# One square-root buffer for the gates, and earlier loads for the first tile and the FFN

## The diff under test

The square-root buffer tb is one instead of one for each set, and Square waits for its last reader. With the room thus freed the buffers are laid out anew: the weight slabs of the gates lie where tb of the first set lay, the constant rows and ld_W lie behind the gates' sets, and the first tile's x (its first four blocks in the slabs' place, as the slabs are done with) and the FFN weights go to the first set. The rows are loaded in one DMA after the loads of x in phase 2, and halved there. SyncE issues the FFN weights four at a time after the scan of the last panel but one, then two by two. VectorE forms the first signs among the first tile's y, and GpSimd takes the first two rstd before the third and fourth row sums. The first slabs wait until the second tile of x has been read.

```diff
@@ -82,23 +82,23 @@
 
     gx_ap = [f32v(0, 2048), f32v(24576, 2048)]
     ab_ap = [f32v(8192, 2048), f32v(32768, 2048)]
-    tb_ap = [f32v(16384, 2048), f32v(40960, 2048)]
-    slab_ap = [bfv(49152 + 2048 * i, 1024) for i in range(4)]
-    wld = bfv(57344, 8192)
-
-
-    def xd_ap(e):
-        if e < 4 or e >= 8:
-            return f32v(2048 * (e % 4), 512)
-        return f32v(20480 + 2048 * (e - 4), 512)
-
-    u_ap = [f32v(8192 + 2048 * i, 512) for i in range(2)]
-    r1_ap = [f32v(12288 + 4096 * i, 1024) for i in range(4)]
-    f_ap = [f32v(28672 + 4096 * i, 1024) for i in range(4)]
-    rows_ap = f32v(45056, 3072)
+    tb_ap = f32v(40960, 2048)
+    slab_ap = [bfv(16384 + 2048 * i, 1024) for i in range(4)]
+    rows_ap = f32v(49152, 3072)
     ldbh = rows_ap[:, 0:1024]
     fsc = rows_ap[:, 1024:2048]
     fbi = rows_ap[:, 2048:3072]
+    wld = bfv(61440, 8192)
+
+
+    def xd_ap(e):
+        if e < 4 or e >= 8:
+            return f32v(16384 + 2048 * (e % 4), 512)
+        return f32v(32768 + 2048 * (e - 4), 512)
+
+    u_ap = [f32v(40960 + 2048 * i, 512) for i in range(2)]
+    r1_ap = [f32v(24576 + 4096 * i, 1024) for i in range(4)]
+    f_ap = [f32v(4096 * i, 1024) for i in range(4)]
     sgn = a3[:, 0:8192]
     a2v = pair(a2, CH)
 
@@ -106,7 +106,7 @@
         return a3[:, 8192 + (t % 2) * 4096: 8192 + (t % 2 + 1) * 4096]
 
     def x1v(j):
-        return bfv(73728 + 2048 * (j % 3), 1024)
+        return bfv([45056, 47104, 77824][j % 3], 1024)
 
     def x1tv(j):
         return a2v[:, :, j * 128:(j + 1) * 128]
@@ -133,7 +133,6 @@
     d_xd = [sem(f"d_xd{i}") for i in range(8)]
     d_xa = [sem(f"d_xa{i}") for i in range(4)]
     d_wt = [sem(f"d_wt{i}") for i in range(4)]
-    d_ldb = sem("d_ldb")
     d_rows = sem("d_rows")
     d_out = [sem(f"d_out{i}") for i in range(4)]
     s_const = sem("s_const")
@@ -356,6 +355,9 @@
                 e.tensor_scalar_add(a2[:, o * 2048 + t * 512: o * 2048 + (t + 1) * 512],
                                     bank((t * CH + o) % 8), vcol("bxf", o)).then_inc(s_xbf, 1)
 
+        e.wait_ge(d_rows, 16)
+        e.tensor_scalar_mul(ldbh, ldbh, 0.5).then_inc(s_ldbh, 1)
+
 
         e.wait_ge(s_ae, 2)
         e.wait_ge(s_xbf, 32)
@@ -370,7 +372,7 @@
             e.tensor_mul(gx_ap[p], gx_ap[p], xv).then_inc(s_gm, 1)
             e.wait_ge(s_tb, n + 1)
             e.wait_ge(s_gm, n + 1)
-            e.tensor_mul(gx_ap[p], gx_ap[p], tb_ap[p]).then_inc(s_xin, 1)
+            e.tensor_mul(gx_ap[p], gx_ap[p], tb_ap).then_inc(s_xin, 1)
             e.wait_ge(s_xin, n + 1)
             e.wait_ge(s_ab, n + 1)
             if n == 0:
@@ -419,8 +421,6 @@
         def scaled(i):
 
             e.wait_ge(s_p7, i + 1)
-            if i == 0:
-                e.wait_ge(d_rows, 16)
             if i >= 4:
                 e.wait_ge(d_out[i % 4], 16 * (i // 4))
             e.scalar_tensor_tensor(f_ap[i % 4], banks2(b7(i)), 2.0, fsc,
@@ -439,29 +439,29 @@
             e.tensor_scalar_mul(st("nm2", i), st("sum2", i), -1.0 / D).then_inc(s_n2, 1)
 
 
-        for u in range(5):
-            y(u)
-        e.wait_ge(d_ldb, 16)
-        e.tensor_scalar_mul(ldbh, ldbh, 0.5).then_inc(s_ldbh, 1)
-        for u in range(5, CH):
+        signs(0)
+        signs(1)
+        y(0)
+        y(1)
+        signs(2)
+        y(2)
+        y(3)
+        signs(3)
+        for u in range(4, CH):
             y(u)
 
         y(8)
         r1(0)
-        signs(0)
-        signs(1)
+        signs(4)
+        signs(5)
         y(9)
         x1(0)
         y(10)
-        signs(2)
-        signs(3)
+        signs(6)
+        signs(7)
         r1(1)
-        signs(4)
-        signs(5)
         y(11)
         x1(1)
-        signs(6)
-        signs(7)
         scaled(0)
         y(12)
         r2(0)
@@ -536,9 +536,11 @@
             e.activation(ab_ap[p], psB.ap(), AF.Sigmoid,
                          bias=vcol("bgaf" if d == 0 else "bgab", o)).then_inc(s_ga, 1)
             e.wait_ge(s_ab, n + 1)
-            e.activation(tb_ap[p], ab_ap[p], AF.Square).then_inc(s_sqa, 1)
+            if n >= 1:
+                e.wait_ge(s_xin, n)
+            e.activation(tb_ap, ab_ap[p], AF.Square).then_inc(s_sqa, 1)
             e.wait_ge(s_sqa, n + 1)
-            e.activation(tb_ap[p], tb_ap[p], AF.Sqrt, bias=1.0, scale=-1.0).then_inc(s_tb, 1)
+            e.activation(tb_ap, tb_ap, AF.Sqrt, bias=1.0, scale=-1.0).then_inc(s_tb, 1)
 
         def gelu(u):
             t, o = divmod(u, CH)
@@ -656,32 +658,32 @@
             e.dma_start(out_hbm.ap()[i * 128:(i + 1) * 128, :], f_ap[i % 4]
                         ).then_inc(d_out[i % 4], 16)
 
+        e.dma_start(rows_ap, rows_hbm.ap()).then_inc(d_rows, 16)
+        e.wait_ge(s_gap, 16)
         e.wait_ge(s_h, 15)
         for u in range(4):
             xd(u)
+        for k in range(4):
+            wt(k)
         e.wait_ge(s_h, 16)
         for u in range(4, 8):
             xd(u)
-        e.dma_start(ldbh, rows_hbm.ap()[:, 0:D]).then_inc(d_ldb, 16)
         xa(0)
         xa(1)
+        wt(4)
+        wt(5)
         for u in range(8, 12):
             e.wait_ge(s_y, u - 7)
             xd(u)
-        for k in range(4):
-            wt(k)
-        e.dma_start(rows_ap[:, D:3 * D], rows_hbm.ap()[:, D:3 * D]).then_inc(d_rows, 16)
+        wt(6)
+        wt(7)
         e.wait_ge(s_y, 8)
         xa(2)
         xa(3)
-        for k in range(4, 6):
-            wt(k)
         xd(12)
         xd(13)
         xt(0)
         xa(4)
-        wt(6)
-        wt(7)
         xd(14)
         xd(15)
         xt(1)
@@ -740,6 +742,7 @@
             e.dma_start(slab_ap[2 + p], w_hbm["Wgaf" if d == 0 else "Wgab"].ap()[:, o * 1024:(o + 1) * 1024]
                         ).then_inc(d_slab[2 + p], 16)
 
+        e.wait_ge(s_xg, 8)
         slabs(0)
         slabs(1)
         e.wait_ge(s_const, 1)
@@ -785,11 +788,13 @@
             e.wait_ge(s_sc, i + 1)
             e.tensor_tensor(f_ap[i % 4], f_ap[i % 4], fbi, ALU.add).then_inc(s_fb, 1)
 
-        for j in range(4):
-            xa_row(j)
+        xa_row(0)
+        xa_row(1)
 
         rstd1(0)
+        xa_row(2)
         rstd1(1)
+        xa_row(3)
         bias_row(0)
         rstd2(0)
         rstd1(2)
```

## The program it belongs to

```python
def _rglru(x, a_logit, Wx, bx, Wgx, bgx, Wga, bga, Wo, bo, reverse):
    a_expit = jax.nn.sigmoid(a_logit)
    x = x @ Wx + bx
    gate_x = jax.nn.sigmoid(x @ Wgx + bgx)
    gate_a = jax.nn.sigmoid(x @ Wga + bga)
    a = gate_a * a_expit
    xin = jnp.sqrt(1.0 - a * a) * (gate_x * x)
    h = _linear_scan(a, xin, reverse)
    return h @ Wo + bo

# attention block, x: (8, 2048, 1024), all weights 1024 x 1024
xg = gelu(x)
m = (_rglru(xg, fwd...) + _rglru(xg, bwd..., reverse=True)) / 2 + x
x1 = _layernorm(x + (gelu(m) @ ld_W + ld_b + x))
# FFN with the signs of its weights
w = (weights >= 0) * 2 - 1
out = _layernorm(x1 + clip((x1 @ w.T) * scale + bias, -100, 100))
```

## Where the time went without the edit

| | |
|---|---|
| time, median of 3 runs | 629.65 us (629.33 to 629.68) |
| the profiled execution's own time | 630.59 us |
| its span, on the slowest core | 628.6 us (cores 620.9 to 628.6) |
| TensorE matmul busy | 564.7 us (90%), 2560 instructions |
| VectorE busy | 326.7 us (52%) |
| ScalarE busy | 281.7 us (45%) |
| GpSimd busy | 142.2 us (23%) |
| moved by DMA | 62.89 MB, mean 100 GB/s |
| chain that ended last, TensorE's share | 77% |
| chain that ended last, DMA's share | 9% |

### One profiled run, no edit

The page is one execution under the profiler, slowest core; times in us unless marked ns, Lnnn a source line. Parts: engine busy times, 40 slices in busy tenths (PEclk is TensorE's granted clock), DMA queues, the critical chain, the costliest instruction groups (busy, mean ns, idle before and its releaser), DMA issues.

```text
span 628.6 us, 7036 instructions; the slowest of 8 cores (620.9 to 628.6 us)
## 1 busy us (share of the span) xinstructions
PE 564.7 (90%) x2560; PEld 251.4 (40%) x2560; DVE 326.7 (52%) x284; ACT 281.7 (45%) x236; POOL 142.2 (23%) x189
## 2 busy tenths in 40 slices
PE   1779999999999999999999999819999999997950
PEld 0324444444444444444444444304444444443420
DVE  0314410002677777766777763254665665666861
ACT  3052012334777676777767634112333343342332
POOL 1106020000400010000000002213445444555542
PEclk9979999999999999999999999959999999999975
DMA  8999982002492223222321039870546654434421
GB/s 172 155 294 176 167 128 48 1 1 34 58 153 42 33 35 48 35 34 37 49 33 18 3 86 263 317 202 18 133 62 132 160 149 118 101 85 134 133 84 68
DMA packets 42450, 62.89 MB, mean 100 GB/s; under 512 B 19632, under 2 KB 19632, under 8 KB 42288
## 3 DMA queue, kind: packets, MB, share of 16 engines
q1 hardware_dynamic: 31904, 43.52, 26.0%
q0 software_dynamic: 10368, 18.88, 20.7%
q10 hardware_dynamic: 144, 0.04, 0.1%
HBM read 68.72 MB, written 8.39 MB: 123 GB/s over the span
## 4 chain that ended last, share of the span: by engine, by line
PE 77%; DMA 9%; DVE 5%; POOL 3%; issue 2%; ACT 2%; SPq 1%; DVEq 0%; POOLq 0%; ACTq 0%
PE psB L206 22%; PE psA L206 22%; PE psA L247 13%; PE psB L305 6%; PE psB L288 5%; DMA A<-x 4%; PE psA L197 3%; PE psB L197 3%; DMA A<-xn 2%; PE psB L247 2%; DVE A L416 2%; DMA A<-Wffn 1%; POOL A L786 1%; DMA A<-Wxf 1%; DVE A L436 1%
## 5 line engine op out<-in xcount | busy, mean ns | idle before, releaser
L206 PE MATMUL psB<-A 128*128 128x512 bf16 x640 | 141.4, 379 | 0.0
L206 PE MATMUL psA<-A 128*128 128x512 bf16 x640 | 141.4, 379 | 0.0
L247 PE MATMUL psA<-A 128*128 128x512 bf16 x448 | 100.8, 379 | 0.0
L206 PEld LDWEIGHTS psB<-A 128*128 128x128 bf16 x640 | 62.7, 98 | 75.5
L206 PEld LDWEIGHTS psA<-A 128*128 128x128 bf16 x640 | 62.6, 98 | 75.6
L305 PE MATMUL psB<-A 128*128 128x512 bf16 x240 | 58.7, 401 | 20.7 <-DVE A L391 15.3
L551 ACT ACTIVATE A<-A,dvec_sb 128x512 bf16<-128x512 f32 x32 | 22.9, 721 | 98.0 <-DVE A L401 97.9
L247 PEld LDWEIGHTS psA<-A 128*128 128x128 bf16 x448 | 43.8, 98 | 52.9
L373 DVE TENSOR_TENSOR A<-A 128x2048 f32<-128x2048 f32 x16 | 36.7, 2293 | 52.1 <-ACT A L541 52.1
L368 DVE TENSOR_SCALAR A<-A,dvec_sb 128x2048 f32<-128x2048 f32 x16 | 20.6, 1286 | 73.0 <-ACT A L536 72.7
L288 PE MATMUL psB<-A 128*128 128x512 bf16 x240 | 54.2, 379 | 0.9 <-DVE A L408 0.8
(11 more groups left out here) (63 smaller groups left out, 506.0 us busy)
## 6 DMA issues: line engine op xcount, KB each, us to landing
A<-x SPq DMA_DIRECT2D x16, 512.0 KB, 10.5
A<-x SPq DMA_DIRECT2D x32, 256.0 KB, 4.3
A<-xn SPq DMA_DIRECT2D x16, 512.0 KB, 5.2
out<-A SPq DMA_DIRECT2D x16, 512.0 KB, 5.2
A<-Wffn SPq DMA_DIRECT2D x8, 512.0 KB, 11.9
A<-Wxf POOLq DMA_DIRECT2D x8, 256.0 KB, 8.7
A<-Wxb POOLq DMA_DIRECT2D x8, 256.0 KB, 12.0
A<-Wgxf POOLq DMA_DIRECT2D x8, 256.0 KB, 4.0
```

The lines of the kernel that those rows point to most:

```text
L206: last = e.matmul(ps[:, t * 512:(t + 1) * 512], wt[:, k * 128:(k + 1) * 128], mv[:, k * 2048 + t * 512: k * 2048 + (t + 1) * 512], start=k ...
L247: mm = e.matmul(ps, a4[:, c:c + 128], hv[:, k * 2048 + t * 512: k * 2048 + (t + 1) * 512], start=d == 0 and k == 0, stop=d == 1 and k == C ...
```

## On the chip

The kernel now needs 2.6% less time.

The kernel takes 613.77 us (median of 5 runs) where it took 629.65 us: 15.9 us less, a ratio of 0.9743 with a 95% interval of 0.9727 to 0.9758.

The account below looks back on a forecast made before the run. The prediction took TensorE to bound the kernel almost throughout, except in the idle stretch before the first FFN product. Idle 15.3 plus clock 2.2 made 17.5 us: 629.65 - 17.5 = 612.2 us, range 609.5 to 618.5 us.

Parts of the forecast that it names:

- The idle stretch goes entirely: TensorE, between the first tile's phase 5 and the first FFN product: idle from 406.75 to 422.03, all 15.3 us to go.
- The clock loss goes with it, 2.2 us: First FFN product: 5.68 us instead of 3.45 us because the clock has fallen; these 2.2 us were to go.
- GpSimd's first reciprocal deviation stands behind all four row sums, so its new place matters: Before x1(0): the first rstd waits for four row sums, last load at 404; after, only for sq1, done near 396.
- The early constant rows cost nothing under phase 2: Phase 2: the early rows are 1.5 MB, and phase 2 waits for none of them.
- The single square-root buffer is free: Gate stage: costs nothing, as VectorE's next multiply follows the buffer's last reader and Square waits for that multiply already.
- The sum, 17.5 us: Whole kernel: 15.3 us of idle stretch plus 2.2 us of clock loss gone, from 629.65 to 612.2 us.

## Looking back

### Why the prediction was right, and where its size was off

The main cause: before, TensorE stood idle for 15.3 us on the slowest core ahead of the first FFN product, because the signs of the last FFN weights, which end at 421.8 us, and the transpose of the first x1, which lands at 414.0, reached it late. The change issues the weights from 362.7 to 382.3 us, the first of them while the last panel is still being worked on, in place of 381.5 to 413.7 us, and makes the signs from them earlier in VectorE's order. The wait is gone on all eight cores. With the weights and signs alone put back to their old places the kernel took 619.1 and 619.7 us, and TensorE waited 4.9 us on seven cores, where VectorE's order alone set it, and 7.3 us on the slowest, where the last load was late too. The early weights and signs are needed but not enough: the transpose's chain must come in time too. What the weights' earlier issue is worth without the signs' new places was not run.

- *The idle stretch goes entirely.* Right. TensorE was busy from 404 to 408 us throughout, and the first FFN product began at 406.60 us. The forecast had the last weights by 401 us, from 200 GB/s. They had landed by 394.5, for the loads went faster (248 GB/s from 376 to 380 us), and their signs were made by 401.8. It had the first x1 at 398 us and the transpose at 404; x1 was ready at 399.7, being slowed by a row sum of GpSimd beside it, and the transpose landed at 403.0.
- *The clock loss goes with it, 2.2 us.* Right. Behind idle stretches of 15.3, 9.3, 7.3 and 7.0 us the first FFN product took 5.68, 5.10, 5.86 and 6.01 us; without one, 3.45 us.
- *GpSimd's first reciprocal deviation stands behind all four row sums, so its new place matters.* Half right. The wait was real, but it took late loads as well as the order: the load that landed at 404 us was that of the third row sum (the forecast calls it the last), and the fourth landed near 405.5. With GpSimd's old order put back under the early loads the kernel kept the whole gain (0.9752 of before, against 0.9743), and the first FFN product waited at most 0.54 us. With the new order alone, put into the kernel before, 5.1 of the 15.9 us came.
- *The early constant rows cost nothing under phase 2.* Right, and by themselves they bring nothing measurable either: with these rows loaded late again the ratio was 0.9749. But the rows and GpSimd's order share one slack. With both put back together TensorE waited 7.0 us for the transpose and the kernel took 620.2 and 620.8 us, where the kernel before took 627.4 us on that chip. So before the change several delays lay on top of each other, and their single worths don't add up to the gain.
- *The single square-root buffer is free.* Right: alone it gave 1.0012 of the time before, with an interval from 0.9993 to 1.0031. That Square waits for VectorE's multiply of its own panel, which no row ahead of the forecast showed, this run shows, with at most 1.6 us a time.
- *The sum, 17.5 us.* Somewhat too large; 15.9 us came. The mis-sized term is the idle stretch, taken at 15.3 us from the slowest core of one execution. That execution took 630.59 us, 0.9 us more than the median, and for it the sum nearly holds: between the two profiled executions the slowest core's span fell by 17.3 us, from 628.6 to 611.3. But its eight cores waited 10.5 to 15.3 us, 12.8 us in the mean, and the first FFN product was slowed by 2.3 us in the mean (5.74 - 3.45): 15.1 us, where the mean span fell by 15.4 us, from 624.5 to 609.1. In an execution of the kernel with the single square-root buffer alone, as fast as before, the longest wait was 13.24 us. Core by core the span fell by 9.9 us (core 3, with a wait of 10.5) to 21.0 us (core 7, with 14.8). Most of that difference lies ahead of the wait: core 3 came to the first FFN product some 3 us later than before, core 7 some 3.5 us earlier. How much of the missing 1.6 us each of these makes stays open.

### What to carry to other kernels

Where a wait ends a stage, follow each of its chains to its end; here two chains ended in the same idle stretch, 8 us apart, and removing the delay of one showed only what the other left. Parts that are worth nothing when taken away one by one can share a slack, so take them away together before calling them useless. A wait that differs between cores and between executions (10.5 to 15.3 us over the cores of one, at most 13.24 us in another) gives a range for the gain; here the slowest core of one execution gave its upper end.

### What the runs showed of the hardware

The first x1 took 0.81 us with GpSimd idle (in the kernel before, and with GpSimd's old order put back) and 2.63 us beside a GpSimd row sum. GpSimd's timeline of the kernel after, from 396 us, to be read beside the x1 that ran from 397.09 to 399.72:

```profile
396.84 2.34 POOL L769 TENSOR_TENSOR A<-A 128x1024 f32<-128x1024 f32 x1
```

The row sum began first and ended at 399.18; x1 ended 0.54 us behind it. In the kernel after the delay never reached TensorE. The Trainium skill, page "SBUF — State Buffer", section "SBUF: two separate sides", says that GpSimd and VectorE, the latter in a two-port mode or with two inputs in SBUF, contend for a shared pair of ports, and that whichever starts first holds it for its whole instruction while the other is blocked; this trace, with 2.63 against 0.81 us and x1's end behind the row sum's, agrees.

The issue of one transpose took SyncE 1.31 us in the kernel before, with the DMA engines idle (share 0.00 from 410 to 412 us), and 1.31 us in the kernel after, at a share of 0.50 (400 to 402 us). It took 7.00 us with only GpSimd's order changed, where loads were still going on at a share of 0.98 to 1.03 (398 to 404 us). Everything behind it in SyncE's order waited, the last two FFN weights among it. That the loaded queues cause the long issue was not tested by itself.

TensorE's granted clock fell behind these waits, but not behind the shortest. In the kernel before TensorE stopped at 406.75 us, and the first FFN product ran from 422.03 to 427.71 us. The windows (window, length, PE, PEld, DVE, ACT, POOL, PEclk, DMA share, GB/s) have the clock at 1.00 (2.4 GHz), then at 0.50 (1.2 GHz) through most of that product, then at 1.00 again:

```profile
406.00:408.00 2.00, 0.75 (x4) 0.14 (x2) 0.00 (x0) 0.00 (x0) 2.00 (x2) 1.00 0.32 125
...
410.00:412.00 2.00, 0.00 (x0) 0.00 (x0) 2.00 (x4) 0.55 (x1) 0.00 (x0) 0.50 0.00 0
...
424.00:426.00 2.00, 2.00 (x6) 0.73 (x5) 0.00 (x0) 0.00 (x0) 0.00 (x0) 0.50 0.00 0
...
428.00:430.00 2.00, 2.00 (x11) 0.94 (x10) 1.11 (x1) 0.00 (x0) 0.75 (x1) 1.00 0.00 0
```

With GpSimd's old order put back, the product behind 0.54 us of idling took its usual time (3.61 us in the timeline, as the units around it), at a clock of 1.00 from 404 to 410 us. With the constant rows late as well, it took 6.01 us behind 7.02 us of idling, and on another core 5.30 us behind 3.08 us, there at a clock of 0.58 from 402 to 404 us.
